# Stencil matmuls in 64x64 tiles, with the low part's partition halves exchanged by an on-chip DMA

## The diff under test

- `hmat` holds, beside the matrix, a copy with its two partition halves exchanged, and is loaded in f16 (no f32 copy and conversion).
- After the low part of a step is made, two DMAs copy `plo` to a new buffer `swp` with partitions 0 to 63 and 64 to 127 exchanged.
- The stencil's matmuls take 64 input partitions and 64 output partitions each. Two input halves write different d (different banks) at a time, and a second turn swaps the d. The far term of `phi` needs two of the four tiles and that of `swp` the other two. A half-step has 24 matmuls of 64x64 for 16 of 128x64; both halves go through turn 0 before turn 1.
- The stencil comes 6 steps behind y, the root and the result 8.
- Stores and loads go by lane: a lane is stored when its result is there, and a lane is loaded two steps later. All are issued by SyncE, in the order exchange, store, load.

```diff
+    hm = np.stack([hm, np.roll(hm, SIDE, 0)], 1)
...
-    LAG_HI, LAG_GRAD, LAG_MAG = 4, 5, 7
+    LAG_HI, LAG_SWAP, LAG_GRAD, LAG_MAG, LAG_LOAD = 4, 5, 6, 8, 2
...
+                def swap(s):
+                    sp.wait_ge(lo_done, s.number + 1)
+
+                    need(sp, grad_done, 2 * (s.number + 1 - PARTS))
+                    for side in range(2):
+                        here, there = slice(side * SIDE, (side + 1) * SIDE), slice((1 - side) * SIDE, (2 - side) * SIDE)
+                        sp.dma_start(swp[there, s.three].rearrange("p b c u -> p (b c u)"),
+                                     plo[here, s.three].rearrange("p b c u -> p (b c u)")).then_inc(swapped[s.three], 16)
+
+                def store(s):
+                    sp.wait_ge(out_done, s.number + 1)
...
+                    for e in range(PH):
+                        rows, cols = slice(e * ROWS + 2, e * ROWS + 2 + VALID), slice(s.lane * SUBS * SPAN, (s.lane + 1) * SUBS * SPAN)
+                        sp.dma_start(out[s.unit, e][:, cols], xb[rows, s.slot, s.lane].rearrange("p b c u -> p (b c u)")
+                                     ).then_inc(x_out[s.slot], 16)
...
+                def load(unit, lane):
                     slot = unit % XSLOTS
...
+                    if lane == 0:
+                        sp.wait_ge(x_out[slot], stores(unit - XSLOTS))
+                    if unit < UNITS:
+                        sp.dma_start(xb[:, slot, lane].rearrange("p b c u -> p (b c u)"),
+                                     x_tiles[unit][:, lane * SUBS * SPAN:(lane + 1) * SUBS * SPAN]).then_inc(x_in[slot], 16)
...
+                for n in range(len(steps) + LAG_MAG):
+                    if lagged(n, LAG_SWAP):
+                        swap(lagged(n, LAG_SWAP))
+                    if lagged(n, LAG_MAG):
+                        store(lagged(n, LAG_MAG))
+                    done = n - LAG_MAG - LAG_LOAD
+                    if done >= LANES - 1 and XSLOTS + (done + 1) // LANES - 1 <= UNITS:
+                        load(XSLOTS + (done + 1) // LANES - 1, (done + 1) % LANES)
...
+                def stencil(s, half, turn):
...
+                    for near in range(2):
+                        for low, part in enumerate((phi, swp)):
+                            for side in range(2):
+                                rows, d = slice(side * SIDE, (side + 1) * SIDE), side ^ turn
+
+                                ahead = side == low
+                                for c in range(2) if not near else (1 if ahead else 0,):
+                                    cols = slice(c * SIDE, (c + 1) * SIDE)
+                                    u = 1 if not near else 2 if ahead else 0
                                     for subs, v in kinds:
-                                        src = part[:, s.three, half * HALF + subs.start:half * HALF + subs.stop, :, u:u + UP]
+                                        src = part[rows, s.three, half * HALF + subs.start:half * HALF + subs.stop, :, u:u + UP]
                                         last = T.matmul(
                                             gps[half][cols, d, subs.start * GROUP * UP:subs.stop * GROUP * UP],
-                                            hmat[:, v, d, near, cols], src.rearrange("p b c u -> p (b c) u"),
+                                            hmat[rows, low, v, d, near, cols], src.rearrange("p b c u -> p (b c) u"),
...
+                def gradient(s, turn):
+                    if turn == 0:
+                        pe.wait_ge(hi_done, s.number + 1)
+                        pe.wait_ge(swapped[s.three], 32 * (s.number // PARTS + 1))
+                    for half in range(2):
+                        if turn == 0:
+
+                            need(pe, sq_done, 2 * s.number + half - 1)
+                        else:
+                            pe.wait_ge(turn_done, 4 * s.number + 2 * half + 2)
+                        last = stencil(s, half, turn)
+                        if turn == 1:
+                            last.then_inc(grad_done, 1)
```

More of the change, by code:

```diff
@@ L158, in tables @@
          "ghost": ghost.reshape(P, SIDE), "pick": pick.reshape(P, QX), "sel": sel.reshape(P, MA, 2, 2 * Q16)}
-    return {n: np.ascontiguousarray(a, np.float16 if n == "eh" else np.float32) for n, a in t.items()}
+    return {n: np.ascontiguousarray(a, np.float16 if n in ("eh", "hm") else np.float32) for n, a in t.items()}
 def spectral_gradient_kernel(nc, x_rows, x_tiles, x_strip, w_modes, tab, out, out_top, out_strip):
@@ L178, in spectral_gradient_kernel @@
         t["eh"] = sb("eh_t", [P, 2 * (BLOCKS + PACK) * ROWS], F16)
-        t["hmat"] = sb("hmat", [P, 3, 2, 2, P], F16)
+        t["hmat"] = sb("hmat", [P, 2, 3, 2, 2, P], F16)
         t["ghost"] = sb("ghost_t", [P, SIDE])
@@ L445, in modes_pass @@
         masked = sb("masked", [P, SUBS, PACK], at=mod)
-        ew_raw, hm_raw = sb("ew_raw", [P, W], at=mod), sb("hm_raw", [P, 12 * P], at=mod)
+        ew_raw = sb("ew_raw", [P, W], at=mod)
         mixed_ps = ps("mixed_ps", [P, MS, QU, QX, C], mod)
@@ L571, in _ @@
                 A.activation(ew_hi[:], ew_raw[:], ACT.Copy).then_inc(tables_hi, 1)
-                A.activation(t["hmat"][:], hm_raw[:].rearrange("p (v d n m) -> p v d n m", v=3, d=2, n=2), ACT.Copy)
                 A.activation(comb[0:RI].rearrange("r (a s) c -> r a s c", a=MA), xs[:].rearrange("r (s a) c -> r a s c", a=MA),
@@ L648, in _ @@
                 sp.dma_start(ew_raw[:], tab["ew"]).then_inc(raw_in, 16)
-                sp.dma_start(hm_raw[:], tab["hm"].rearrange("p v d n m -> p (v d n m)")).then_inc(raw_in, 16)
+                sp.dma_start(t["hmat"][:], tab["hm"]).then_inc(raw_in, 16)
                 sp.dma_start(t["eh"][:], tab["eh"]).then_inc(raw_in, 16)
@@ L693, in gradient_pass @@
         gt = sb("gt", [P, C, PH, UP], F16, at=gr)
-        phi, plo = (sb(n, [P, PARTS, SUBS, GROUP, UG], F16, at=gr) for n in ("phi", "plo"))
+        phi, plo, swp = (sb(n, [P, PARTS, SUBS, GROUP, UG], F16, at=gr) for n in ("phi", "plo", "swp"))
         sq = [sb(f"sq{half}", [P, 2, HALF_COLS], at=gr) for half in range(2)]
@@ L703, in gradient_pass @@
         ghost_ps, ghosts = sem("ghost_ps"), sem("ghosts")
+        swapped = [sem(f"swapped{i}") for i in range(PARTS)]
+        turn_done = sem("turn_done")
         y_done, x1_done, hi_done, lo_done = sem("y_done"), sem("x1_done"), sem("x1_hi"), sem("x1_lo")
@@ L728, in stores @@
         def stores(unit):
-            return 16 * sum(PH * (2 if u < FULL and u % TILES == 0 else 1) for u in range(unit % XSLOTS, unit + 1, XSLOTS))
+            return 16 * sum(PH * (LANES + (u < FULL and u % TILES == 0)) for u in range(unit % XSLOTS, unit + 1, XSLOTS))
         def lanes_of(unit):
@@ L738, in _ @@
             def _(sp):
-                for unit in range(UNITS):
-                    sp.wait_ge(out_done, (unit + 1) * LANES)
-                    slot = unit % XSLOTS
[L742 to L756, removed]
-                        sp.dma_start(xb[:, slot, 0].rearrange("p b c u -> p (b c u)"), x_strip).then_inc(x_in[slot], 16)
@@ L758, in _ @@
-                sp.wait_ge(out_done, len(steps))
-                slot = UNITS % XSLOTS
-                sp.dma_start(out_strip, xb[:, slot, 0].rearrange("p b c u -> p (b c u)")).then_inc(x_out[slot], 16)
+                def swap(s):
[5 more added lines that the diff above has]
+                                     plo[here, s.three].rearrange("p b c u -> p (b c u)")).then_inc(swapped[s.three], 16)
@@ new lines, in store @@
+                def store(s):
+                    sp.wait_ge(out_done, s.number + 1)
+                    if s.strip:
+                        sp.dma_start(out_strip, xb[:, s.slot, 0].rearrange("p b c u -> p (b c u)")).then_inc(x_out[s.slot], 16)
+                        return
+                    for e in range(PH):
+                        rows, cols = slice(e * ROWS + 2, e * ROWS + 2 + VALID), slice(s.lane * SUBS * SPAN, (s.lane + 1) * SUBS * SPAN)
+                        sp.dma_start(out[s.unit, e][:, cols], xb[rows, s.slot, s.lane].rearrange("p b c u -> p (b c u)")
+                                     ).then_inc(x_out[s.slot], 16)
+                    if s.lane == LANES - 1 and s.unit < FULL and s.unit % TILES == 0:
+                        for e in range(PH):
+                            sp.dma_start(out_top[s.unit // TILES, e].rearrange("h (l v) -> h l v", l=LANES),
+                                         xb[e * ROWS:e * ROWS + 2, s.slot, :, 0].rearrange("p l c u -> p l (c u)")
+                                         ).then_inc(x_out[s.slot], 16)
@@ new lines, in load @@
+                def load(unit, lane):
+                    slot = unit % XSLOTS
+                    if lane == 0:
[3 more added lines that the diff above has]
+                                     x_tiles[unit][:, lane * SUBS * SPAN:(lane + 1) * SUBS * SPAN]).then_inc(x_in[slot], 16)
+                    elif lane == 0:
```

(29 more changed lines are left out.)

## The computation

```python
# layer 0: group norm, 32x32 low modes of the 2D FFT mixed over channels, inverse FFT
low = jnp.fft.rfft2(_gn(x), axes=(1, 2))[:, :32, :32, :]
out_low = jnp.einsum('bxyc,xycd->bxyd', low, W)
x = x + irfft2(pad(out_low))
# layer 1: group norm, 3x3 mean, Sobel pair, magnitude
v = _gn(x)
pooled = _avg_pool3_same(v)
gx, gy = _depthwise3(pooled, kx), _depthwise3(pooled, ky)
x = x + jnp.sqrt(gx * gx + gy * gy + 1e-6)
```

## The kernel as it stood

| | |
|---|---|
| time, median of 3 (range) | 588.08 us (588.07 to 588.35) |
| profiled execution, time | 587.28 us |
| profiled execution, span of its slowest core | 584.7 us |
| TensorE busy | 481.3 us (82%) |
| VectorE busy | 406.1 us (69%) |
| ScalarE busy | 347.7 us (59%) |
| GpSimd busy | 193.7 us (33%) |
| DMA traffic | 113.93 MB, mean 195 GB/s |
| chain that ended last | TensorE 58% (stencil 43%, y 14%) |

### Profiler output for the unedited kernel

The page is one execution under the profiler, slowest core; times in us unless marked ns, Lnnn a source line. Parts: engine busy times, 40 slices in busy tenths (PEclk is TensorE's granted clock), DMA queues, the critical chain, the costliest instruction groups (busy, mean ns, idle before and its releaser), DMA issues.

```text
span 584.7 us, 13528 instructions; the slowest of 8 cores (571.9 to 584.7 us)
## 1 busy us (share of the span) xinstructions
PE 481.3 (82%) x5804; PEld 259.3 (44%) x5804; DVE 406.1 (69%) x525; ACT 347.7 (59%) x387; POOL 193.7 (33%) x163
## 2 busy tenths in 40 slices
PE   0386698976537659999999999999999999999960
PEld 0122232323425336655566555575555755555430
DVE  0656776755357935778888888778888887887751
ACT  0001111214235703888888888888888888888780
POOL 1300000000000002555555555555555555555460
PEclk9878797989677957999999999999999999999995
DMA  8999999980995000057676776677766867653156
GB/s 206 304 271 306 313 324 316 285 286 30 278 340 212 0 1 2 1 131 231 222 221 172 243 224 219 164 241 230 225 211 164 266 211 222 167 130 93 39 129 164
DMA packets 15931, 113.93 MB, mean 195 GB/s; under 512 B 2048, under 2 KB 2304, under 8 KB 11296
## 3 DMA queue, kind: packets, MB, share of 16 engines
q1 hardware_dynamic: 15520, 112.41, 64.0%
q0 software_dynamic: 352, 0.66, 0.4%
HBM read 78.85 MB, written 34.21 MB: 193 GB/s over the span
## 4 chain that ended last, share of the span: by engine, by line
PE 58%; DVE 6%; ACT 2%; issue 1%; POOL 0%; DVEq 0%; ACTq 0%; POOLq 0%
PE gps L835 43%; PE yps L813 14%; DVE gt L941 3%; DVE xb L909 1%; ACT mps L879 1%; PE yps L798 1%; DVE xb L935 1%; ACT phi L864 1%; ACT sq L873 0%; POOL ssum L770 0%; PE yps L785 0%; DVE plo L928 0%; PE gps L785 0%; DVE xb L917 0%; ACT gt L884 0%
## 5 line engine op out<-in xcount | busy, mean ns | idle before, releaser
L770 POOL TENSOR_TENSOR ssum<-sq 128x512 f32<-128x512 f32 x146 | 186.5, 1278 | 211.8 <-ACT sq L873 211.4
L873 ACT ACTIVATE sq<-gps 128x1024 f32<-128x1024 f32 x146 | 148.4, 1019 | 55.5 <-PE gps L835 55.5
L835 PE MATMUL gps<-phi,hmat 128*64 128x512 f16 (+1 forms) x1296 | 155.1, 365 | 2.5 <-ACT sq L873 2.5
L835 PE MATMUL gps<-plo,hmat 128*64 128x512 f16 (+1 forms) x1296 | 152.6, 361 | 0.0
L909 DVE SCALAR_TENSOR_TENSOR xb<-yps,y_unscale,xb 128x1024 f32<-128x1024 f32 (+1 forms) x80 | 93.5, 1177 | 72.9 <-PE yps L813 72.9
L385 DVE BATCH_NORM_STATS2 bn<-xb 128x6 f32<-128x512 f32 x128 | 77.5, 679 | 53.5 <-DMA xb<-x_rows 53.5
L338 PE MATMUL zps<-xb,fh_t 128*64 128x512 f32 x256 | 70.8, 707 | 45.3 <-DMA xb<-x_rows 35.1
L835 PEld LDWEIGHTS gps<-plo,hmat 128*64 128x64 f16 x1296 | 74.0, 111 | 54.2
L928 DVE SCALAR_TENSOR_TENSOR plo<-xb,lift,phi 128x1040 f16<-128x1040 f32 (+1 forms) x80 | 94.6, 1190 | 4.0 <-ACT phi L864 4.0
L864 ACT ACTIVATE phi<-xb,lift 128x1040 f16<-128x1040 f32 (+1 forms) x80 | 84.4, 1067 | 17.7 <-DVE xb L917 17.7
L935 DVE SCALAR_TENSOR_TENSOR xb<-xb,mean,mps 128x1024 f32<-128x1024 f32 (+1 forms) x80 | 92.6, 1165 | 3.3 <-ACT mps L879 3.3
(11 more groups left out here) (116 smaller groups left out, 187.6 us busy)
## 6 DMA issues: line engine op xcount, KB each, us to landing
xb<-x_tiles SPq DMA_DIRECT2D x18, 2080.0 KB, 8.5
xb<-x_rows SPq DMA_DIRECT2D x16, 2048.0 KB, 23.6
out_units<-xb SPq DMA_DIRECT2D x72, 455.0 KB
wt_t<-w_dram SPq DMA_DIRECT2D x2, 2048.0 KB, 26.9
hm_raw<-hm_dram SPq DMA_DIRECT2D x1, 768.0 KB, 7.3
xb<-x_strip SPq DMA_DIRECT2D x1, 520.0 KB, 3.4
out_strip<-xb SPq DMA_DIRECT2D x1, 520.0 KB
eh_t<-eh_dram SPq DMA_DIRECT2D x1, 352.0 KB, 7.5
```

Source lines behind the costliest of these rows:

```text
L770: nc.gpsimd.tensor_tensor(ssum[:, s.two, half * HALF_COLS:(half + 1) * HALF_COLS], sq[half][:, 0], sq[half][:, 1], ALU.add).then_inc(sum_d ...
L835: last = T.matmul(gps[half][cols, d, subs.start * GROUP * UP:subs.stop * GROUP * UP], hmat[:, v, d, near, cols], src.rearrange("p b c u -> ...
L873: A.activation(sq[half][:], gps[half][:], ACT.Square).then_inc(sq_done, 1)
```

## A guess before measuring

It took the late exchange to bound the step at about 4.9 us: 10 to 15 us lost over some 52 steps, 8 returned by the last 20, lag costing 4, lane stores saving some 5; 594 us, range 564 to 634.

## On the chip

New time over old: 1.146, so slower.

| | before | after |
|---|---|---|
| time, median (range) | 588.22 us (588.07 to 589.36), 4 runs | 674.47 us (668.29 to 676.23), 4 runs |
| ratio to before | | 1.146, 95% interval 1.141 to 1.151 |
| span of the slowest core | 584.7 us | 674.0 us |
| TensorE busy in the span | 481.3 us | 461.1 us |

A forecast was written before the change was run, and what follows sets the result against it.

The forecast's parts named there:

- the exchange's delay: From result's end to the exchange's landing: 1.7 us of latency and 4.2 of queued data make 5.9 us.
- The stencil in 64x64 tiles saves 0.9 us of 3.60: Stencil on TensorE: 12 rounds of 512 columns for 16 if four tiles run at once, saving 0.9 us a step.
- ScalarE alone, at 3.9 to 4.3: Gradient stage: ScalarE needs 3.9 to 4.3 us a step, above TensorE's some 3.7 after the change.
- Two periods must hold the result's end plus the exchange's delay: Stencil's wait for the exchange: 3.87 + 5.9 us in two periods, about 4.9 us a step, 10 to 15 lost.
- The DMA engines would need 4.2 us a step: Transfers: the exchange adds 0.27 MB to 1.0 MB a step; at 300 GB/s flat out, 4.2 us of DMA.
- The last steps come back to 4.2 us and return 8: Kernel's end: the last 20 steps, without loads, run at about 4.2 us and return 8 us.
- One step more of lag costs 4: Step pipeline: one more step of lag costs 4 us.
- Storing by lane shortens the end by some 5: Kernel's end: storing by lane cuts the 11.5 us between last result and end by some 5 us.
- The bad side named in the forecast: Transfer queue: seven small transfers a step cost more than their bytes; step beyond 5.3 us, time beyond 630 us.

## Review

### Why the prediction was wrong: the direction right, the exchange's delay too small

The change lets TensorE compute the stencil in four 64x64 tiles, for which the low part of each step has to be copied with its partition halves exchanged. The forecast was 594 us, range 564 to 634, from 588; the kernel takes 674.47 us. Slower was right, the size was not, and the time lies outside the range. The forecast's terms add up to 589 to 594 us, and it took their upper end.

**The main cause.** SyncE issues the exchange of a step's low part only after it has waited for another step's result and has issued four stores and a load; then the exchange queues behind their data. TensorE idles until it lands: it waited before the stencil 18 times in the 32 steps from 300 to 500 us, 57 us in all. With the exchange issued ahead of them, by one changed number, the kernel took 584.24 us instead of 674.47. With only the load put behind it, it took 624.14 us. With every transfer kept but the exchange not waited for by the stencil, it took 574.57 us.

**The stencil in 64x64 tiles saves 0.9 us of 3.60: held, with 0.82.** At full clock the stencil of a step takes 2.78 us in the timeline after, where it took 3.60. From its chain of work (start us, us, what):

```profile
414.92 0.99 PE yps L836 x32
415.90 2.78 PE gps L856 x72
```

A factor of 0.77, near the 0.75 of the count, fits four tiles at work at once. Without the exchange the kernel took 550.39 us, with steps of 4.15 us and VectorE busy for 4.01 of them, ScalarE for 3.94. The forecast named ScalarE alone, at 3.9 to 4.3; the 3.9 held, and for the 4.3 no row was given.

**Two periods must hold the result's end plus the exchange's delay: the mechanism held, and two of its terms were too small.** Between the end of a step's y matmuls and the stencil two steps later lie the result of that pass, the exchange behind it and its landing. The sum put 3.87 us to the end of the result and 5.9 us from there until the exchange has landed, thus 4.9 us a step. Measured after y's matmuls end: 4.40 us to the result's end (425.31 to 429.71); 2.16 us of issuing stores and load until the first exchange is issued (431.87), which the sum left out altogether; 0.51 us until the second is issued (432.38); 5.0 us, the median from 300 to 500 us, until it lands. These are 12.07 us, 6.03 us a step, where the trace has 6.25 (192 ScalarE instructions, four to a step, in 300 us):

```profile
300.00:600.00 300.00, 209.68 (x4224) 123.10 (x4224) 197.02 (x172) 191.11 (x192) 120.41 (x96) 0.89 0.71 202
```

The 2.16 us are the least of that kind; the median from 300 to 500 us is about 2.5, which gives 6.2 us a step. Two waits of TensorE agree: they end at 429.05 and 447.38, 13.1 and 12.0 us after the y matmuls of two steps earlier. The landing time itself was nearly as expected, 5.0 us of the 5.9. So the failed step is the delay behind the result: it was taken from bytes and latency alone, 5.9 us, and the issuing engine's work was put at nothing; it measured 2.16 + 0.51 + 5.0 = 7.67 us. The same sum for the order with the load behind the exchange, with 1.9 us from the result to the first exchange's issue (median), the same 4.40 and 0.51 and 3.5 us to landing, gives 5.2 us a step; 5.37 was measured.

**The granted clock was not in the sum.** Between 300 and 600 us the clock is 0.89 and TensorE is busy for 4.37 us a step (209.68 us over 48 steps); at 1.00, without the exchange, it is 3.90 (206.63 over 53). That is 0.47 us of the 2.10 us between the two steps, the rest is idle time. The Trainium skill, page "TensorE: Matmul & The Clock Gate", section "HAM oscillation — how this bites in real kernels", describes this pattern, in which waiting for a DMA between bursts of matmuls puts the clock back each time. The trace agrees for the wait that ends at 429.05: 0.50 is granted in the 5 us after a stretch with 1.38 of 5 us busy. Not every wait did so: behind one of 1.51 us, which ends at 421.18, 1.00 was granted.

**The DMA engines would need 4.2 us a step: no limit in the changed kernel.** The share is 0.71 between 300 and 600 us after, at 6.25 us a step. With the exchange issued first it is 0.87 from 300 to 500 us at 5.0 us a step, thus 4.4 us of DMA a step. Why that kernel stops at 584 us and does not reach 550 is open: in the same 200 us SyncE issues transfers for 166 us, 4.2 us a step, and the exchange's transfer is still 11.6% of the chain of work. No run gave the exchange an issuing engine of its own, which would tell the two apart.

**The last steps come back to 4.2 us and return 8: missed.** The last 15 steps took 9.6 us more instead, 76.7 us for 67.1. Only the load of the strip falls among them, but the exchange still waits behind result and stores, and TensorE waited 14.3 us for it there. With the exchange issued first the same 15 steps took 63.7 us.

**One step more of lag costs 4: not seen. Storing by lane shortens the end by some 5: it shortened it by 8.3.** Counted from VectorE's first addition of y, the fourth result ends 4.2 us later than before the change. With the exchange issued first, and the same lag, the first result ends 0.9 us later than before and the fourth 0.25 us earlier, so the 4.2 us belong to the wait and not to the lag. The last result is followed by 3.2 us instead of 11.5.

**The bad side named in the forecast** was small transfers that cost more than their bytes, with steps beyond 5.3 us and a time beyond 630 us. This is close to what happened: stores, load and exchange keep SyncE for 1.62 + 0.38 + 1.11 = 3.11 us of a step, as most of its rows show. But it was given too little weight, although the trace of before shows that issuing takes time. There four stores of 455 KB each kept SyncE for over 5 us:

```profile
421.47 5.32 SPq L744 DMA_DIRECT2D out_units<-xb  x4
```

### What to carry to other kernels

When a transfer is put between two engines, write down its whole deadline: what the issuing engine waits for first, the issue time of every instruction ahead (0.4 to 0.7 us each here), the data queued ahead, the landing, and how many periods have to hold it. A transfer for which a compute engine waits goes ahead of bulk stores and loads in the issuing order, above all ahead of a wait for a later event; here that order alone was worth 90 us. And an estimate of a wait on TensorE needs a second term for the lower clock after it.

### What the runs showed of the hardware

- **Landing times of an on-chip exchange of 130 KB**, issued on the queue of the stores and loads: 5.0 us in the changed kernel, 3.5 us with no load directly ahead, both medians from 300 to 500 us, and 2.2 us at the least over either whole run.
- **Issuing is work of its own.** A store of 28 rows of 4,160 bytes keeps SyncE for 0.39 us (median), an exchange of 64 rows of 2,080 bytes for 0.59 us, a store of top rows for some 0.7 us.
- **VectorE's low part ends 1.10 us after GpSimd's pair of sums when the two overlap.** In the change it takes 1.68 us where they overlap more, and 1.29 us where the sums are nearly over. Its mean from 300 to 500 us was 1.29 us before the change and is 1.57 us without the exchange, where VectorE is the busiest engine. The rows of the changed kernel:

```profile
424.91 2.50 POOL L793 TENSOR_TENSOR ssum<-sq 128x512 f32<-128x512 f32 x2 [3.08 <-ACT sq L910]
425.50 1.28 DVE L947 SCALAR_TENSOR_TENSOR xb<-yps,y_unscale,xb 128x1024 f32<-128x1024 f32 x1 [0.82 <-PE yps L836]
...
434.29 2.54 POOL L793 TENSOR_TENSOR ssum<-sq 128x512 f32<-128x512 f32 x2 [6.88 <-ACT sq L910]
...
436.64 1.29 DVE L966 SCALAR_TENSOR_TENSOR plo<-xb,lift,phi 128x1040 f16<-128x1040 f32 x1
```

The sums end at 427.41 and 436.83, the low parts at 428.51 and 437.93. The operation at 425.50, which reads one input from PSUM, runs under the same sums at its usual 1.28 us. This lengthening is the larger part of the 0.5 us by which the result ends later than forecast. The Trainium skill, page "SBUF — State Buffer", section "Who interferes with whom", says that a VectorE instruction with two inputs in SBUF contends with a GpSimd instruction that reads SBUF. The trace agrees, with 1.10 us after the end of the sums both times; no run here moved the sums to test it.
